# Row maxima of the attention stage in two halves, with one pair of heads per step and one transfer per half

## What was changed

The maxima of 16 heads (a half) are split, turned, copied and sent as one: `max_vector`, `max_tensor` and `max_scalar` take a part. The turned maxima of a half lie in 64 dense rows and go to `q_blocks` in one transfer instead of four; they land in rows 24 to 27 for all four heads of a quad. The turned maxima now use banks 6 and 7 as fills of their own (FM0, FM1); every fill has a number from a table, `fill_order`. TensorE computes one pair per step in all eight steps (before: pairs 4 and 5 in step 4, 6 and 7 in step 5). The first half is turned in step 5, the second in step 1 of the next sequence. On VectorE the rotation stands behind pair 4 instead of 5, and the adapter keys behind pair 6 instead of behind the maxima.

```diff
-            MX = sc("row_max", [P, 4, 2, 2, QUADS // 2])
-            MXS = sc("max_split", [P, 4, 2, 2, QUADS])
-            MXT = sc("max_t", [P, TOK], F32R)
+            MX = sc("row_max", [P, 2, 2, QUADS // 2, 4])
+            MXS = sc("max_split", [P, 2, 2, 2 * QUADS // 2 * 4])
+            MXT = sc("max_t", [P // 2, TOK], F32R)
...
-            PAIRS = ((0,), (1,), (2,), (3,), (4, 5), (6, 7), (), ())
+            @classmethod
+            def fill_order(cls):
+                front = [cls.FX, cls.FQK, cls.FV, cls.FA, cls.FQT0, cls.FQT1, cls.FKT0, cls.FAT0]
+                order = [(f, 0) for f in front + [cls.FKT1, cls.FAT1]]
+                order += [(cls.FX, 1), (cls.FQK, 1), (cls.FV, 1), (cls.FM0, 0), (cls.FA, 1), (cls.FQT0, 1),
+                          (cls.FM1, 0), (cls.FQT1, 1), (cls.FKT0, 1), (cls.FAT0, 1)]
+                for b in range(NSEQ):
+                    if 0 < b + 1 < NSEQ:
+                        order += [(cls.FKT1, b + 1), (cls.FAT1, b + 1)]
+                    if b > 0:
+                        order += [(cls.FM1, b), (cls.FO0, b - 1), (cls.FO1, b - 1)]
+                    if b + 2 < NSEQ:
+                        order += [(f, b + 2) for f in front[:4]]
+                    if b + 1 < NSEQ:
+                        order += [(cls.FM0, b + 1)]
+                    if b + 2 < NSEQ:
+                        order += [(f, b + 2) for f in front[4:]]
+                return order + [(cls.FO0, NSEQ - 1), (cls.FO1, NSEQ - 1)]
...
+            def fill_ready(self, pe, f, b):
+
+                n = self.number[f, b]
+                if n > 1:
+                    pe.wait_ge(self.mread[n % 2], n // 2)
+                return ps[:, 6 + n % 2, :]
...
             def maxima_blocks_sync(self, sp, b, part):
-                sp.wait_ge(self.mxt_sb, b + 1)
-                for t in range(4):
-                    at = 32 * t + 16 * part
-                    sp.dma_start(QB[32 * t + 24:32 * t + 28, 4 * part:4 * part + 4, t, :].bitcast(F32),
-                                 MXT[at:at + 16, :].bitcast(F32)).then_inc(self.qb[part], 16)
+                self.used_up(sp, self.FM0 + part, b)
+                sp.dma_start(QB[24:28, 4 * part:4 * part + 4, :, :].bitcast(F32),
+                             MXT[:].bitcast(F32)).then_inc(self.qb[part], 16)
...
                         sp.wait_ge(later_lo, 1 + 2 * b + slot)
                         sp.dma_start(w_raw[:, self.next_weights(b, slot)], w_ffn1[2 * b + slot]
                                      ).then_inc(in_raw[slot], 16)
+                    if b > 0:
+                        self.maxima_blocks_sync(sp, b, 1)
                     if blocks:
-                        for part in range(2):
-                            self.query_blocks_sync(sp, b + 1, 1 - par, part)
-                            self.maxima_blocks_sync(sp, b + 1, part)
+                        self.query_blocks_sync(sp, b + 1, 1 - par, 0)
+                        self.maxima_blocks_sync(sp, b + 1, 0)
+                        self.query_blocks_sync(sp, b + 1, 1 - par, 1)
...
                 if g % 4 == 0:
-                    pe.wait_ge(self.qb[g // 4], 128 * (b + 1))
+                    pe.wait_ge(self.qb[g // 4], 80 * (b + 1))
...
+                        if maxima:
+                            self.sq_tensor(pe, b + 1, 1 - par, g)
                         if g in (0, 1) and late:
                             self.turn_tensor(pe, b + 1, [self.FAT1 if g else self.FKT1])
+                        if g == 1 and out:
+                            self.max_tensor(pe, b, 1)
...
+                        if g == 5 and maxima:
+                            self.max_tensor(pe, b + 1, 0)
                         if g == 6 and front:
-                            self.turn_tensor(pe, b + 2, [self.FQT0])
-                        if g == 6 and maxima:
-                            self.max_tensor(pe, b + 1)
-                        if g == 6 and front:
-                            self.turn_tensor(pe, b + 2, [self.FQT1])
+                            self.turn_tensor(pe, b + 2, [self.FQT0, self.FQT1])
...
+            def max_scalar(self, act, b, part):
+                bank = self.filled(act, self.FM0 + part, b)
+                if part == 1:
+                    act.wait_ge(self.qb[0], 80 * (b + 1))
+                elif b is not FIRST:
+                    act.wait_ge(self.qb[1], 80 * b)
+                act.copy(MXT[:], bank[0:P // 2, 0:P]).then_inc(self.read(self.FM0 + part, b), 1)
...
+                        if m == 3 and maxima:
+                            self.max_vector(dve, b + 1, 0)
...
-                        if m == 5 and front:
+                        if m == 4 and front:
                             self.rope_vector(dve, b + 2)
+                        if m == 6 and front:
+                            self.adapter_keys_vector(dve, b + 2)
                     if maxima:
-                        self.max_vector(dve, b + 1)
-                    if front:
-                        self.adapter_keys_vector(dve, b + 2)
+                        self.max_vector(dve, b + 1, 1)
```

More of the change, by code:

```diff
@@ L803, in program @@
         class Attention:
-            FX, FQK, FV, FA, FQT0, FQT1, FKT0, FAT0, FKT1, FAT1 = range(10)
-            PAIRS = ((0,), (1,), (2,), (3,), (4, 5), (6, 7), (), ())
+            FX, FQK, FV, FA, FQT0, FQT1, FKT0, FAT0, FKT1, FAT1, FO0, FO1, FM0, FM1 = range(14)
+            @classmethod
[16 more added lines that the diff above has]
+                return order + [(cls.FO0, NSEQ - 1), (cls.FO1, NSEQ - 1)]
             def __init__(self):
                 self.norm = Norm("at", xn_a)
+                self.number = {fill: n for n, fill in enumerate(self.fill_order())}
                 self.mdone = sem("at_fill")
@@ L838, in __init__, with filled, used_up, read @@
                 self.mask_kept, self.mask_hi, self.mask_lo = sem("at_mask_kept"), sem("at_mask_hi"), sem("at_mask_lo")
[L841 to L872, removed]
+            def fill_ready(self, pe, f, b):
[3 more added lines that the diff above has]
+                return ps[:, 6 + n % 2, :]
+            def filled(self, eng, f, b):
+                n = self.number[f, b]
+                eng.wait_ge(self.mdone, n + 1)
+                return ps[:, 6 + n % 2, :]
+            def used_up(self, eng, f, b):
+                n = self.number[f, b]
+                eng.wait_ge(self.mread[n % 2], n // 2 + 1)
+            def read(self, f, b):
+                return self.mread[self.number[f, b] % 2]
             @staticmethod
@@ L905, in query_blocks_sync @@
                     sp.wait_ge(self.sk, 8 * (b - 1) + 4 * (part + 1))
-                self.used_up(sp, self.half_front(b), self.FQT1)
+                self.used_up(sp, self.FQT1, b)
                 for t in range(4):
@@ L925, in sync @@
                     self.query_blocks_sync(sp, FIRST, 0, part)
+                for part in range(2):
                     self.maxima_blocks_sync(sp, FIRST, part)
@@ L976, in turn_x_tensor @@
             def turn_x_tensor(self, pe, b):
-                bank = self.fill_ready(pe, self.half_front(b), self.FX)
+                bank = self.fill_ready(pe, self.FX, b)
                 pe.wait_ge(self.norm.xn_ready, b + 1)
@@ L984, in project_a_tensor @@
                 pe.wait_ge(self.cl, b + 1)
-                bank = self.fill_ready(pe, self.half_front(b), self.FA)
+                bank = self.fill_ready(pe, self.FA, b)
                 for kc in range(KC):
@@ L991, in project_x_tensor @@
             def project_x_tensor(self, pe, b, f, lo, width):
-                half = self.half_front(b)
-                self.used_up(pe, half, self.FX)
-                bank = self.fill_ready(pe, half, f)
+                self.used_up(pe, self.FX, b)
+                bank = self.fill_ready(pe, f, b)
                 for kc in range(KC):
@@ L1006, in turn_tensor @@
             def turn_tensor(self, pe, b, fills):
-                half = self.half_front(b)
                 for f in fills:
                     if f in (self.FAT0, self.FAT1):
-                        self.used_up(pe, half, self.FA)
+                        self.used_up(pe, self.FA, b)
                         stack, g0 = AS, 4 * (f == self.FAT1)
@@ L1029, in sq_tensor @@
                     for f in (self.FKT0, self.FAT0):
-                        self.used_up(pe, self.half_front(b), f)
-                    if b is not FIRST:
-                        pe.wait_ge(self.mxt_sb, b)
+                        self.used_up(pe, f, b)
                 if m == 4:
                     for f in (self.FKT1, self.FAT1):
-                        self.used_up(pe, self.half_front(b), f)
+                        self.used_up(pe, f, b)
                 pe.wait_ge(self.sqread, 16 * b + 2 * m + 2)
@@ L1044, in sq_tensor, with max_tensor @@
                             mm.then_inc(self.sq, 1)
[L1046 to L1049, removed]
+            def max_tensor(self, pe, b, part):
```

(110 more changed lines are left out.)

1 line of the change is left out of this document (removed).

## What the kernel has to compute

```python
q, k, v = split_heads(h @ Wq), split_heads(h @ Wk), split_heads(h @ Wv)
q, k = rope(q), rope(k)
scores = einsum('bhqd,bhkd->bhqk', q, k) / sqrt(d) + mask
w = softmax(scores)
a_scores = tanh(gate) * softmax(einsum('bhqd,bhkd->bhqk', q, a_k) / sqrt(d))
out = (einsum('bhqk,bhkd->bhqd', w, v) + einsum('bhqk,bhkd->bhqd', a_scores, a_v)) @ Wo
```

## Where the time went without the edit

| what | value |
|---|---|
| time, median of 3 runs | 762.27 us (759.84 to 762.65) |
| profiled execution: time / span | 762.52 us / 760.7 us |
| busy TensorE / VectorE / ScalarE / GpSimd | 87% / 58% / 41% / 25% |
| chain that ended last, by engine | TensorE 64%, VectorE 24%, DMA 3%, ScalarE 2%, SP queue 2% |
| from 411.20 to 445.30 us, one sequence: TensorE, VectorE, ScalarE, GpSimd busy | 30.89, 22.75, 17.79, 9.72 us |
| L1337, reduction of a set's adapter scores | x128, mean 417 ns |
| L1340, masked reduction of one head's scores | x256, mean 309 ns |
| L1315, low part of the adapter keys | 0.41 us each |
| `w_raw<-in_w_ffn`, a chunk of 404 KB, issue to landing | 3.3 us (3.5 us between 440 and 466 us) |

### Profiler output for the unedited kernel

One profiled execution on the slowest core, in us unless ns is written; L12 is line 12 of the kernel. 1 busy time (PEld: TensorE's weight loads), 2 busy tenths in 40 slices (PEclk: granted clock), 3 DMA queues, 4 the chain that ended last, 5 costly groups with the idle time before them and its releaser, 6 DMA issues.

```text
span 760.7 us, 13924 instructions
## 1 busy us (share of the span) xinstructions
PE 662.8 (87%) x5384; PEld 532.6 (70%) x5384; DVE 441.1 (58%) x1427; ACT 312.2 (41%) x599; POOL 187.5 (25%) x224
## 2 busy tenths in 40 slices
PE   2766599999999856898999898899694999999998
PEld 1222399999999744566666666666463888888887
DVE  7999845555555435366576767656334454555453
ACT  2112044444444331465536364554252344444442
POOL 7565420000000032041413233231020222222212
PEclk9999689999999975699999999998696999999999
DMA  5343100000000000112021111112020000000000
GB/s 179 115 140 118 65 21 1 1 1 1 1 1 1 14 12 0 43 36 69 19 64 24 54 45 34 44 36 64 7 58 1 1 8 8 8 8 8 8 8 8
DMA packets 20833, 25.36 MB, mean 33 GB/s; under 512 B 2720, under 2 KB 16416, under 8 KB 20512
## 3 DMA queue, kind: packets, MB, share of 16 engines
q1 hardware_dynamic: 20768, 24.47, 11.1%
HBM read 19.75 MB, written 1.05 MB: 27 GB/s over the span
## 4 chain that ended last, share of the span: by engine, by line
PE 64%; DVE 24%; DMA 3%; ACT 2%; SPq 2%; issue 2%; POOL 1%; DVEq 0%; ACTq 0%; PEldq 0%
PE ps L83 16%; PE ps L85 15%; PE ps L84 15%; PE ps L1079 4%; PE ps L651 4%; PE ps L1060 3%; DVE ps L1340 3%; PE ps L1041 3%; DVE xn_then_rope L1360 3%; DVE w_lo L227 3%; DVE row_max L1337 3%; DVE mixed_t L377 2%; PE ps L1063 2%; DVE z L369 2%; SPq L916 2%; DMA q_blocks<-max_t 2%
## 5 line engine op out<-in xcount | busy, mean ns | idle before, releaser
L83 PE MATMUL ps<-w_hi,xt_hi 128*128 128x352 f32 (+4 forms) x368 | 133.6, 363 | 2.2 <-DVE xt_lo L484 1.9
L84 PE MATMUL ps<-w_lo,xt_hi 128*128 128x352 f32 (+4 forms) x368 | 127.9, 348 | 0.0
L85 PE MATMUL ps<-w_hi,xt_lo 128*128 128x352 f32 (+4 forms) x368 | 127.7, 347 | 0.0
L610 ACT ACTIVATE silu_gate<-ps 128x176 f32<-128x176 f32 (+1 forms) x168 | 56.6, 338 | 140.8 <-PE ps L85 140.5
L1337 DVE TENSOR_REDUCE row_max<-ps 128x2 f32<-128x256 f32 x128 | 53.4, 417 | 94.6 <-PE ps L1041 94.6
L1262 ACT ACTIVATE probs<-ps 128x1024 f32<-128x1024 f32 x64 | 65.6, 1024 | 59.5 <-PE ps L1063 59.4
L83 PE MATMUL ps<-w_hi,hidden_t_hi 128*128 128x256 f32 (+1 forms) x272 | 81.9, 301 | 0.0
L83 PEld LDWEIGHTS ps<-w_hi,xt_hi 128*128 128x128 f32 x368 | 71.5, 194 | 9.7 <-DVE xt_lo L484 2.7
L84 PE MATMUL ps<-w_lo,hidden_t_hi 128*128 128x256 f32 (+1 forms) x272 | 76.2, 280 | 0.0
L85 PE MATMUL ps<-w_hi,hidden_t_lo 128*128 128x256 f32 (+1 forms) x272 | 76.2, 280 | 0.0
L85 PEld LDWEIGHTS ps<-w_hi,xt_lo 128*128 128x128 f32 x368 | 71.5, 194 | 6.0
(11 more groups left out here) (170 smaller groups left out, 1377.6 us busy)
## 6 DMA issues: line engine op xcount, KB each, us to landing
w_raw<-in_w_ffn SPq DMA_DIRECT2D x32, 404.0 KB, 3.3
q_blocks<-q_t SPq DMA_DIRECT2D x64, 48.0 KB
toeplitz<-in_toep SPq DMA_DIRECT2D x16, 128.0 KB, 2.1
residual<-in_x SPq DMA_DIRECT2D x2, 512.0 KB, 4.6
ctx_t<-in_ctx_t SPq DMA_DIRECT2D x1, 1024.0 KB, 7.3
wa_raw<-in_w_attn SPq DMA_DIRECT2D x1, 1024.0 KB, 4.9
q_blocks<-max_t SPq DMA_DIRECT2D x64, 8.0 KB
out<-residual SPq DMA_DIRECT2D x8, 128.0 KB, 1.7
```

Source lines behind the costliest of these rows:

```text
L83: pe.matmul(out, hi, w_hi, start=first, stop=False)
L84: pe.matmul(out, hi, w_lo, start=False, stop=False)
L85: return pe.matmul(out, lo, w_hi, start=False, stop=last)
L610: act.activation(self.silu_of(u), self.parts(u)[0], ACT.Silu).then_inc(self.silu, 1)
```

## A guess before measuring

TensorE was taken as waiting only a few of about 34 us per sequence. Halves 2 to 3 us longer over seven sequences, less some 2 us at the stage's start, gave about 15 us more: 777 us, range 764 to 788.

## Measured

The kernel now needs 4.1% more time.

The changed kernel takes 792.50 us (792.45 to 794.54, 4 runs) against 761.68 us: a ratio of 1.0414, with a 95% interval of 1.0387 to 1.0441. It is 31 us slower.

What follows compares the result with a forecast made beforehand.

Steps and rivals of the forecast that it cites:

- the two places of the loss: Attention stage: second half's maxima sent behind both weight chunks; first query turn waiting about 2 us on adapter keys behind pair seven.
- The way out that it named: Attention stage: split and chunk move early enough that second maxima never end last; about 743 us; faster by over 0.5%: 0.12.
- up to about a microsecond more: Second maxima's transfer: added to landing at 463.1 if it queues behind the 404 KB chunk.
- the halves together are 2 to 3 us longer per sequence: Attention stage: first half from 15.3 to 18 to 19 us; second loses about 2.3 us of waits, gains about 2.
- At best some 21 us: Attention stage: eight-step pairs and early first half remove most TensorE waits on maxima, transfer and rotation, 3.2 us per sequence.
- the other side: Faster outcome: second maxima never end last, the gain stands alone, about 743 us; faster by over 0.5%: 0.12.

## Review

### Why the prediction was wrong in its size

The forecast was 777 us, with a range up to 788 us; the time was 792.5 us. The direction and the two places of the loss were right. What failed is the price per sequence: the clock stood in it at nothing, and a wait was counted as saved that stayed.

**The main cause of the loss is the place of one issue.** The sync engine issued the second half's maxima behind the second weight chunk, which waits for GpSimd's split of the first: the maxima were ready at 469.38 us and were issued at 477.70 us. With that issue alone put ahead of the chunk the kernel took 760.1 us instead of 792.5 us. The prediction read this from the trace before, where the chunk's issue ended at 460.53 us and the score step began at 460.62 us, and said that the first half of a sequence (steps 0 to 3) would go from 15.3 to 18 or 19 us; in sequences 1 to 5 it went to 19.3 us. The way out that it named, that the split would move early enough, did not open: the split began 12.96 us into the sequence, and 12.95 us before. The landing took 3.9 us from the start of the issue, where the forecast had 2.6 us and up to one more. With the same issue put just ahead of the 404 KB chunk it took 3.1 us, so queueing made up 0.8 us, within the "up to about a microsecond more"; about 0.5 us are left, which the forecast did not have; whether the new form of the transfer or the traffic beside it makes them, no run tells. The Trainium skill, page "DMA: Bandwidth & Descriptors", section "Queues, rings and completion order", says that each DMA engine consumes the descriptors of a ring in order; the landing of 3.9 us behind the chunk and 3.1 us ahead of it agrees with that.

**The second cause was read rightly too.** The first query turn waited behind the adapter keys for 13.1 us in six sequences, 2.2 us each; about 2 us were forecast. With the keys moved ahead by one pair, and nothing else, the kernel took 774.0 us.

**What failed is the step "the halves together are 2 to 3 us longer per sequence".** They were 6.9 us longer in each of sequences 1 to 5: 4.8 us of idle time and 2.1 us of slower work.

- The slower work was left out. The prediction priced the waits at their own length and put the clock at nothing. In steps 4 to 7 of sequence 4 TensorE was busy 19.54 us at a granted clock of 0.79, where the kernel before had 17.36 us at 0.96. Behind the late transfer it was granted 0.50 for 3.9 us, and 0.54 over the 3.7 us behind the keys. With the maxima issued behind the wait for the split but ahead of the second chunk, so that step 4 of sequence 4 began 1.2 us earlier in its sequence, the same half had 17.36 us again, at 0.90. Against a half at full clock (18.14 us, in sequence 0 of the kernel with the issue moved, with the wait for the keys in it) the 21.78 us are 3.6 us more; the kernel before already had 0.7 us of such a difference (18.11 us in sequence 0, 18.85 in sequences 1 to 5).
- The saving in the second half (steps 4 to 7) was counted too high. The forecast took about 2.3 us of waits off it. Of TensorE's waits before, only 0.56 us (the rotation's read) and 0.77 us (the maxima's transfer) lay there. The wait for the row maxima, which is the larger, lay in step 3, in the first half, where nothing removed it:

```profile
457.76 0.50 PE L1041 MATMUL ps<-ka_t,q_t 32*128 32x256 f32 x4 [1.76 <-DVE row_max L1340]
```

So the second half was forecast 0.3 us shorter and came out 2.9 us longer, 2.2 us of it in busy time and 0.7 us in idle time; the first half was forecast 2.7 to 3.7 us longer and came out 4.0 us longer. In five sequences that is about 22 us over the middle of the forecast. The miss of the total is only 15.5 us, partly by luck, since other terms came out better than forecast: sequences 6 and 7 cost 1.6 us together where 5 stood for them, and the start of the stage gave 4.3 us where 2 stood for it.

The Trainium skill, page "TensorE: Matmul & The Clock Gate", section "HAM oscillation — how this bites in real kernels", describes a kernel in which each wait for a transfer sends the engine back to the half clock for the work that follows; the traces agree for the late transfer, for the mask product behind it took 0.79 or 0.80 us in every one of the seven sequences, and 0.49 us in the same sequences of the kernel before, at step 0. It is not the whole account here: with the late transfer taken away, steps 4 to 7 still had 0.79 in four of the five sequences.

**The stall was taken as equal in seven sequences.** In sequences 6 and 7 TensorE has less to do beside it, so it weighs more: with the issue moved, step 3 fell from 10.66 to 5.70 us in sequence 6 and from 9.65 to 3.51 us in sequence 7, by 5.0 and 6.1 us, where the forecast had 2.7 to 3.7.

**The gain was right in sum and wrong in place, which is luck.** "At best some 21 us" was reckoned as 3.2 us of TensorE's waits in each sequence. With both costs taken away the kernel took 741.4 us, 20.6 us under the kernel before, and close to the 743 us given for the other side. But the largest wait in the body did not go. The waits for the row maxima fell from 14.2 to 10.1 us only because two of them lay in sequence 6; in step 3 of every sequence from 1 to 6 TensorE still waits 1.7 us, since VectorE has two reciprocals and the pair before it to work off first. The transfer's 6.9 us and the rotation's 3.4 us did go, but part of that was lost again in the clock, and the body of the stage won 0.45 us per sequence. The gain is at the start of the stage (6.7 us in the trace, some 2.5 us of which belong to that one execution; the forecast had 2), in sequence 0 (3.2 us) and in sequence 6 (12.0 us). In sequence 6 the kernel before ran two pairs in step 4 and two in step 5, with TensorE waiting 1.82 us for VectorE in each, at the half clock. Its windows, steps 4 and 5 of sequence 6:

```profile
528.58:535.73 7.15, 5.33 (x45) 3.49 (x46) 2.08 (x11) 1.02 (x1) 0.00 (x0) 0.50 0.32 87
535.73:542.94 7.21, 5.39 (x47) 3.55 (x45) 3.45 (x20) 1.78 (x2) 1.88 (x1) 0.50 0.00 0
```

With one pair per step, and both costs taken away, the same two steps took 4.06 and 2.63 us. No run separates the spreading from the earlier start of the first half, so which of them gives how much of that was only argued.

### What to carry to other kernels

An engine that issues transfers is a list worked in order: when an issue is moved, look at what the ones ahead of it wait for, not only at when its own data are ready. Price a new wait of TensorE with the clock behind it: here 3.9 us of work behind the late transfer ran at 0.50, which is about 2 us more than at full clock, and taking waits away returned from 1.2 times to twice their length. Place each wait in the step where it stands before counting it as saved. Look at the first and last rounds by themselves, for here a mean over sequences hid that nearly all of the gain lay in them.

### What the runs showed of the hardware

The clock depends on more than the wait just ahead. In the run with only the issue moved, steps 4 to 7 have the same instructions and the same waits in sequences 1 to 5, and took 19.09 us at a granted clock of 0.92 in sequence 1, but 21.72 us at 0.79 in sequence 2. With the maxima issued behind the wait for the split but ahead of the second chunk (TensorE then waits for them 1.85 us in sequence 4 instead of 2.99) they took 19.5 to 19.6 us in all of sequences 1 to 5. Behind the same wait of 2.19 us for the adapter keys the eight matmuls of the first query turn took 1.94 us in sequence 4 of the changed kernel, and 1.06 us in that run. Even with both moves, where TensorE is busy 19.37 of 19.45 us, one sequence has 0.78 in this half and the next 0.89, at 19.45 and 17.44 us. What sets it apart from one sequence to the next was not settled.
